# A fused vision layer on one core: part of a step's attention and routing moves from the third expert tile to the first and second

### What is the reference?

```python
# x: (64, 12, 224, 224) float32; E = 192, 12 heads, 8 experts of width 768, the best 2 of each token
pooled = x.reshape(64, 12, 14, 16, 14, 16).sum(axis=(3, 5))
h = einsum('bcij,ce->bije', pooled, channel_weights).reshape(64, 196, 192)

q, k, v = split(layernorm(h) @ w_qkv)            # per head of 16
qk = einsum('bhnd,bhmd->bhnm', q * scale, k)
attn = relu(1 + qk + qk * qk / 2)
attn = attn / attn.sum(-1, keepdims=True)
h = h + (attn @ v) @ w_proj + b_proj

flat = layernorm(h).reshape(-1, 192)
probs = softmax(flat @ router_w.T)
top_w, top_i = top_k(probs, 2)
top_w = top_w / top_w.sum(-1)
for e in range(8):
    w_e = sum(top_w * (top_i == e), -1)[:, None]
    out += w_e * (gelu(flat @ w1[e] + b1[e]) @ w2[e] + b2[e])
h = h + out
```

### Which lines change?

Only the table of the order changes; operations, operands and semaphores stay. `S5` moves ahead of `W1` of the first tile, and `S6.0` and `S6.1` from the second tile to the end of the first. `S6.2` to `S8.3` follow earlier, and `S10`, `R` and the second tile's pick `L` with its loads `B` and `J` now stand at the end of the second tile, in place of the third tile's head and of the middle of the second. The rank matmuls `S9` on TensorE stand behind one more chunk, `M1`. In the third tile `I` stands behind `L` and `B`, and the `P` words go from 12, 10, 6 and 0 to 10, 8, 7 and 3 over the four lists.

```diff
 ORDER = [
-    """S1 M2 S2 P P L J P N0 N1 N2 X0 M3 W0 X1 S3 N3 P Z0 P P S4 B P M4 M5 W1 P P Z1 P P P Y N4 S5 N5""".split(),
-    """M0 M1 M2 X0 S6.0 P S6.1 N0 N1 S6.2 P <I M3 X1 N2 P N3 W0 P S6.3 S7.0 <F <A S7.1 Z0 P P S8.0 L B M4 M5 J S8.1 P P
-       W1 P Z1 P""".split(),
-    """M0 S8.2 S8.3 S10 R P <N4 <N5 <Y V.0 S11 S9 M1 V.1 M2 <I W0 V.2 N0 P X0 Z0 V.3 M3 N1 N2 P X1 W1 M4
-       I P L B Z1 P P M5 <F Q0 Q1 Q2 Q3 <A""".split(),
-    """M0 <Y <N3 <N4 <N5 <J M1 <F <A""".split(),
+    """S1 M2 S2 L J P N0 N1 P N2 X0 M3 W0 X1 S3 N3 P Z0 P P M4 S4 B P M5 S5 W1 P P P P Z1 S6.0 Y N4 S6.1 N5""".split(),
+    """M0 S6.2 M1 S6.3 P M2 X0 S7.0 N0 S7.1 P P <I N1 M3 S8.0 X1 N2 P P S8.1 N3 W0 <F <A P S8.2 M4 Z0 S8.3 P M5 W1
+       S10 R L B J Z1 P""".split(),
+    """M0 <N4 <N5 <Y V.0 S11 M1 S9 P V.1 M2 P V.2 <I W0 N0 X0 V.3 Z0 P M3 N1 P N2 P X1 W1 M4 P L B I Z1 P M5
+       <F Q0 Q1 Q2 Q3 <A""".split(),
+    """M0 <Y <N3 P <N4 P <N5 <J P M1 <F <A""".split(),
 ]
```

### Where does the old version spend its time?

The page is one execution under the profiler, slowest core; times in us unless marked ns, Lnnn a source line. Parts: engine busy times, 40 slices in busy tenths (PEclk is TensorE's granted clock), DMA queues, the critical chain, the costliest instruction groups (busy, mean ns, idle before and its releaser), DMA issues.

```text
span 1444.7 us, 26940 instructions
## 1 busy us (share of the span) xinstructions
PE 1249.4 (86%) x7299; PEld 1104.3 (76%) x7299; DVE 954.6 (66%) x3405; ACT 591.4 (41%) x1127; POOL 608.8 (42%) x485
## 2 busy tenths in 40 slices
PE   4867675789898989898989898989899879999986
PEld 3756554688787878787878888888788768898876
DVE  6798888386878786768687868686845233333443
ACT  1121223244444444444444444444445334454554
POOL 0003335424554454554545454545454553343332
PEclk9975557899999999999999999999999989999998
DMA  8679878567777777777786878786543555444554
GB/s 308 240 253 342 284 244 276 163 191 234 213 238 215 235 216 233 199 252 193 225 224 219 232 222 229 216 233 208 149 109 77 175 93 116 97 95 84 113 130 99
DMA packets 126505, 284.42 MB, mean 197 GB/s; under 512 B 24773, under 2 KB 70454, under 8 KB 126454
## 3 DMA queue, kind: packets, MB, share of 16 engines
q1 hardware_dynamic: 83350, 242.56, 50.5%
q0 software_dynamic: 43104, 41.25, 17.3%
HBM read 228.79 MB, written 54.95 MB: 196 GB/s over the span
## 4 chain that ended last, share of the span: by engine, by line
PE 31%; DMA 24%; issue 15%; POOL 13%; DVE 11%; ACT 3%; SPq 1%; another core or an unknown queue 1%; POOLq 1%; ACTq 0%; DVEq 0%
DMA rows_d<-rows,sloti 13%; PE ps L996 12%; PE ps L965 11%; DMA result<-ys,ridx 8%; POOL rows_d L616 7%; POOL result L631 6%; DVE red L1071 4%; PE ps L805 2%; PE ps L912 2%; DMA xr<-rows_d 1%; ACT hid L730 1%; DVE stats L1199 1%; PE ps L1026 1%; ACT rows L719 1%
## 5 line engine op out<-in xcount | busy, mean ns | idle before, releaser
L631 POOL DMA_INDIRECT result<-ys,ridx x210 | 338.8, 1613 | 327.0 <-issue 136.7
L616 POOL DMA_INDIRECT rows_d<-rows,sloti x256 | 257.9, 1008 | 482.1 <-DMA rows_d<-rows,sloti 189.6
L996 PE MATMUL ps<-w2a,hid 128*128 x2520 | 455.9, 329 | 5.7 <-ACT hid L730 5.7
L996 PEld LDWEIGHTS ps<-w2a,hid 128*128 128x128 f32 x2520 | 419.2, 192 | 17.7 <-issue 8.3
L1071 DVE TENSOR_REDUCE red<-xbuf 128x21 f32<-128x672 f32 x448 | 358.3, 841 | 8.3 <-DMA xbuf<-x 7.2
L730 ACT ACTIVATE hid<-ps,b1s 128x512 f32<-128x512 f32 (+1 forms) x344 | 221.4, 654 | 246.3 <-PE ps L965 182.3
L1308 DVE TENSOR_TENSOR xl<-ps,xh 128x512 fp32r<-128x512 f32 (+1 forms) x58 | 37.2, 641 | 214.6 <-ACT xh L749 214.6
L965 PE MATMUL ps<-xh,w1h 128*128 128x512 f32 (+1 forms) x344 | 159.8, 465 | 20.7 <-ACT hid L730 8.6
L1331 DVE TENSOR_TENSOR w1l<-w1r,w1h 128x768 fp32r<-128x768 f32 x114 | 107.7, 950 | 56.7 <-ACT w1h L742 46.3
L965 PE MATMUL ps<-xb,w1h 128*128 128x512 f32 (+1 forms) x344 | 136.4, 397 | 0.0
L965 PE MATMUL ps<-xh,w1l 128*128 128x512 f32 (+1 forms) x344 | 136.2, 396 | 0.0
(11 more groups left out here) (165 smaller groups left out, 1589.9 us busy)
## 6 DMA issues: line engine op xcount, KB each, us to landing
xbuf<-x SPq DMA_DIRECT2D x224, 672.0 KB
w1r<-L_ffn_w SPq DMA_DIRECT2D x118, 384.0 KB
xr<-rows_d SPq DMA_DIRECT2D x48, 402.0 KB
result<-h1s SPq DMA_DIRECT2D x32, 294.0 KB
w2a<-L_ffn_w SPq DMA_DIRECT2D x8, 576.0 KB
rows_d<-rows,sloti POOLq DMA_INDIRECT x256
rows_d<-pad SPq DMA_DIRECT2D x9, 402.0 KB
result<-ys,ridx POOLq DMA_INDIRECT x210
```

Of the source, the lines that this page charges most:

```text
L616: pool.indirect_dma_start(rows_d, bass.IndirectOffsetOnAxis(ap=sloti[:, k * NT + t:k * NT + t + 1], axis=0), rows[:, t, :], None).then_inc ...
L631: pool.indirect_dma_start(out, bass.IndirectOffsetOnAxis(ap=ridx[:, b, n:n + 1], axis=0), ys[:, b, n, :], None, compute_op=ALU.add).then_i ...
L996: last = mm(yout(g, b, n), hid[:, m % 3, cols], w, start=False, stop=m == MC - 1 and n % 2 == 1)
```

### How long did it take before?

| what | value |
|---|---|
| median of 3 runs | 1457.03 us (1452.78 to 1472.32) |
| profiled execution | 1446.48 us, span 1444.7 us |
| TensorE, busy | 1249.4 us (86% of the span) |
| VectorE, busy | 954.6 us (66%) |
| ScalarE, busy | 591.4 us (41%) |
| GpSimd, busy | 608.8 us (42%) |
| granted TensorE clock, mean | 0.922 |

### What was predicted before the run?

TensorE was taken as the bound between about 240 and 1010 us. Minus 38, plus 13, plus 16 and minus 8 sum to minus 17 us, head and tail unchanged: 1440 us, 8 times in 10 between 1416 and 1464.

### What happened to the run time?

Slower: a run takes 2.0% more time than it did.

The changed kernel takes 1483.83 us (median of 10 runs, 1475.87 to 1487.95) against 1458.49 us before (10 runs): the ratio is 1.0195, with a 95% interval of 1.0156 to 1.0233. It became slower, by 25 us between the medians and by some 28 us by the ratio. Ratios and intervals compare fast runs alone (the rest, slower at a lower clock, are left out), while a median of the kernel before is over all its runs, so that a ratio and a difference of medians can lie some us apart. In the profiled executions the spans are 1485.6 and 1444.7 us; the profiled execution before took 1446.48 us, less than its median, so the two traces lie 40.9 us apart.

A forecast was written before the change was run, and what follows sets the result against it.

The forecast's parts named there:

- the time at which TensorE reaches X0: Third tile: TensorE arrives some 13 us after S8.3, before the late pick's rows; new wait about 1.5 us a step, plus 16 us.
- price of a hidden chunk: On TensorE: a chunk M takes about 2.2 us, from ten matmuls in 4.47 us.
- The removed wait: Rank matmuls on TensorE no longer wait some 3.5 us a step for VectorE's mask: minus 38 us.
- the waits for rows in the second tile: The scatter starts a little earlier, taking some 8 us off the 17.7 us of TensorE's waits for rows.
- A second term: S6.0, directly after S5 on TensorE, waits for two 0.52 us ScalarE copies; about 1.2 us a step with hand-over, plus 13 us.
- The strongest way to the other side: Late pick holds third tile's rows and first weights back 4 to 5 us a step; ScalarE blocks at W0: 1475 us.

### Why was the prediction wrong?

**The outcome and its main cause.** Forecast were 1440 us, 17 us less than before, within 1416 to 1464; measured were 1483.83 against 1458.49 us, a ratio of 1.0195 (1.0156 to 1.0233). The main cause is the late pick. The change does hide the wait of TensorE's rank matmuls for VectorE's mask, but since VectorE now picks the next expert list only after routing, TensorE waits some 4.7 us a step for the rows that it turns at X0 in the third tile: 47.0 us in ten steps, where there was no such wait before. The second cause is smaller: S6.0, a part of attention that now follows S5 directly on TensorE, waits some 2 us a step for two copies by ScalarE. Beside each of these waits for rows, and beside seven of eleven waits for the copies, the granted clock falls to half (0.50, or 1.2 of 2.4 GHz). With the pick alone put back the changed kernel took 1440.5 us (43 us less), with S6.0 and S6.1 alone moved behind the chunks N4 and N5 it took 1453.87 us (30 us less), with both 1426.99 us, 0.9811 (0.9708 to 0.9914) of the kernel before. So these two places carry the whole loss, and the rest of the change is a gain. The kernel before with only the pick and its loads moved late took 1519.25 us, 1.0419 of its time.

**The step that failed: the time at which TensorE reaches X0.** The prediction set VectorE's pick at 10 us behind S8.3, the last stage before routing, the rows 4.1 us and an issue later, and TensorE's arrival at X0 at 13 us, hence a wait of 1.5 us a step, 16 us in all. The first two were nearly right: in one step read from the trace the pick was written 9.4 us after the end of S8.3 (598.08 to 607.46), and X0 started 4.4 us after that. TensorE was ready not after 13 but after 9.2 us, in this step and in all others. The 13 us aren't itemised in the prediction, but its price of a hidden chunk accounts for the error: four chunks M lie on that way, and a chunk had been priced at 2.2 us, from ten matmuls in 4.47 us. That row fell into a stretch at half clock. The windows of the kernel before over that row, and over 15 matmuls of the same line 7 us later, show it (length, busy time and count of TensorE and of its weight loads, granted clock, DMA share, GB/s):

```profile
598.26:602.73 4.47, 4.47 (x10) 2.98 (x10) 0.50 1.06 327
609.45:612.94 3.49, 3.49 (x15) 2.48 (x14) 1.00 0.11 32
```

At a clock of 1.00 five matmuls take 3.49 / 3 = 1.16 us, half of what was reckoned with. In the changed kernel the four chunks on the way to X0 took 5.0 us at a clock of 1.00, not 8.9; this takes 3.9 us off the 13, and the rest of the way took 4.2 us, much as the 13 left for it. So the wait is 4.5 us instead of 1.5; it came in every step, 4.4 to 5.0 us long. The irony is that the row stood right behind the very wait that the change removes: it was long because of it.

**The removed wait: right as a wait, not as a saving.** The prediction took 38 us off for the mask of the ranks, 3.5 us a step. The waits of TensorE between 240 and 1010 us show 34.9 us before and none after. What that is worth in time is another matter (below).

**Luck: the waits for rows in the second tile.** 8 us were taken off them because the scatter would start earlier, and of 17.7 us one wait of 6.2 us is left there. But the scatter didn't start earlier: its first transfer was issued on average 61.4 us after the start of its step before and 62.2 us after the change. The steps had become longer, 78.1 us on average against 74.5, so that its last transfer came 15.1 us after the start of the next step instead of 16.4. With the pick alone put back these waits were 20.4 us, and with both places put back the waits for rows were 33.8 us in all, more than the 17.7 before.

**A second term was mis-sized: the copies.** 1.2 us a step were set down for S6.0, two copies of 0.52 us and a hand-over. Measured were 1.0 to 3.2 us, 21.4 us over ten steps with the 1.2 us that the profile gives to issue. The copies themselves are as short as reckoned. In five of eleven steps they began within 0.3 us of the last recorded matmul of S5, and the wait was 1.0 to 1.2 us; in the other six they began 1.4 to 2.3 us after it, though ScalarE was free, and the wait was 2.3 to 3.2 us. Why this lag varies is open; the ends of matmuls are modelled, so a later end of S5 can't be told from a late hand-over.

**A term was left out: the clock beside a wait.** A wait was priced by its idle time alone. With the measured sizes the prediction's sum is minus 34.9, plus 21.4, plus 47.0, minus 11.5, or plus 22.0 us. Over the steps with tiles the same work (4456 recorded matmuls before, 4455 after) had 20.8 us more of idle time and, on top of it, 19.1 us more of busy time, at a granted clock of 0.93 instead of 0.96. So here the additional waiting cost about twice its length; the factor isn't fixed, for in the kernel before with only the pick late 47.6 us more of idle time stood beside 31.1 us more of busy time. The Trainium skill ("TensorE: Matmul & The Clock Gate", section "HAM oscillation — how this bites in real kernels") describes a loop in which each wait for data lowers the clock anew, so that the cost is paid at every turn. The trace agrees for the waits for rows in the third tile, each of which has a stretch at 0.50 beside it (from 612 to 617 us in the step read); of the shorter waits for the copies some had none.

**What the sum left out on the other side.** TensorE was taken for the bound of this stretch, and a wait on it isn't a gain in full when it goes. With both new waits removed the kernel gained some 27 us on the kernel before by the ratio, where some 75 to 110 us had been expected of it, and in its trace TensorE's idle time over the steps is 70.1 us against 71.2 before: other waits came in place of the mask's. Its chain from 450 to 950 us lies mostly on GpSimd's indirect transfers, 58%, and they had 46% of the chain before already. The rows turned in the second tile can't be loaded before the step before has scattered its own, and TensorE waits for them up to 7.5 us. That this queue is the next bound is read from the chain; no run shortened it.

**The strongest way to the other side** is largely what came: a late pick that holds rows and first weights back by 4 to 5 us a step, with ScalarE blocked at W0, the copy of the first weights, had been given 1475 us. ScalarE waited 41.9 us for first weights there, eight times and up to 5.5 us, where it had not waited before. It had been held the less likely way, since TensorE was thought to reach X0 at 13 us. Whether the late weights cost anything beside the late rows no run shows, for the pick releases both.

### What carries over to other kernels?

Before a duration from a trace is used as a price, look up the granted clock of its stretch: a row behind a wait can be twice as long as the same work elsewhere (ten matmuls in 4.47 us at 0.50, fifteen in 3.49 us at 1.00), and it is just behind waits that one reads. When work moves away from a wait, lay both sides of each new meeting out at full clock, and add to a wait on TensorE the slow stretch that can follow it. An in-order list shared by all engines moves every producer and consumer with a word; here a single word, the pick, was worth 43 us. And look for the chain that stands behind a wait: once both bad places were put back, the 34.9 us taken off the wait for the mask had come back as 35.4 us of other waits, 16.1 of them for rows.

### What did the runs show of the hardware that was not expected?

The length of a wait on TensorE doesn't settle what it costs in clock. In the trace of the changed kernel a wait of 1.17 us for ScalarE's two copies, to 339.68 us, was followed by a stretch at half clock, and one of 2.64 us, to 417.44 us, was not (columns: length, busy time of TensorE, of its weight loads, VectorE, ScalarE and GpSimd with counts, granted clock, DMA share, GB/s):

```profile
338.50:340.60 2.10, 0.93 (x6) 0.89 (x6) 1.66 (x3) 1.62 (x3) 1.69 (x2) 1.00 0.83 257
340.70:344.10 3.40, 3.40 (x12) 3.20 (x11) 1.51 (x3) 0.00 (x0) 2.99 (x2) 0.50 0.80 175
414.79:417.44 2.65, 0.01 (x2) 0.01 (x1) 1.43 (x2) 0.95 (x3) 2.04 (x3) 1.00 0.77 180
417.44:420.44 3.00, 3.00 (x18) 2.94 (x19) 1.86 (x4) 0.67 (x1) 2.69 (x2) 1.00 0.77 164
```

Nor does the same wait cost the same each time: in the kernel before, the eleven waits of the rank matmuls for VectorE's mask were 3.4 to 3.6 us long, and the clock was at half for 3.4 us beside seven of them and for 6.8 us beside four.

In the changed kernel with the pick put back and S6.0 and S6.1 moved behind N4 and N5, the clock fell in the middle of a longer wait and stayed down after it:

```profile
639.02 1.11 PE L805 MATMUL ps<-cst,xr 128*128 128x128 f32 x4 [7.40 <-DMA xr<-rows_d]
```

```profile
603.70:634.00 30.30, 27.21 (x177) 23.76 (x177) 21.71 (x67) 12.19 (x21) 12.81 (x14) 1.00 0.56 180
634.60:644.60 10.00, 5.58 (x23) 5.37 (x24) 1.45 (x4) 1.07 (x2) 5.59 (x4) 0.50 0.85 247
```

TensorE stood idle from 631.6 to 639.0 us, waiting for rows. The clock was 1.00 up to 634 us and 0.50 from 634.6 to 644.6 us, so the first 5.6 us of work after the rows had come ran at half clock.
